# Twelve tap products of 128 rows, loads in row counts of 96 and 128, and a scratch written in whole rows, in a vision transformer with a deformable tokenizer

### What does this kernel compute?

```python
# 64 images of 3 x 84 x 84
h = leaky_relu(batchnorm(conv2d(x, stem_w, stem_b, 4)))          # 96 channels, 21 x 21
offset = conv2d(h, off_w, off_b, 4)                              # 32 numbers at each of 5 x 5 positions
# deform_conv: 16 taps; each samples h bilinearly at its offset position
out = jnp.einsum('bckhw,ock->bohw', sampled, w.reshape(192, 96, 16))
h = leaky_relu(batchnorm(out + b))                               # 25 tokens of 192
h = concat([cls_tok, tokens])                                    # 26 tokens an image
h = h + attn0(layernorm(h))       # 12 heads, q and k normed by head
h = h + ffn0(layernorm(h))        # quantized to integers, 192 -> 768 -> 192
h = h + attn1(layernorm(h))       # scores + q . rel_emb[clip(j - i, -16, 16)]
h = h + moe(layernorm(h))         # 8 experts, 192 -> 768 -> 192, one for each token
```

### Which lines change?

- `dcn`: the channels are kept in 96 rows for three of every four taps; the fourth tap's 96 channels are laid as three blocks of 32 in the rows 96 to 127 of those three. This gives 12 products of 128 rows; the shift has a product of its own, of one row.
- The samples of an image are copied out in four pieces (96 x 300, then three of 32 x 100), those of images 0 and 2 by ScalarE, of 1 and 3 by VectorE.
- The stem weights and first batchnorm constants are loaded in 128 rows in place of 113, the second ones in 128 in place of 97; weights of 97 rows are loaded as 96 and 1.
- The attention weights are loaded after tile 4's positions and the empty slots after tile 8's; head centering (`center_heads`) follows tile 10; expert weights are loaded one expert for every two tiles of the first attention.
- The second fold stands ahead of the first tile's positions; half of the stem's products move behind the next tile's first sample.
- The scratch of the second attention is written as whole rows of 12 x 77 numbers in place of 12 pieces of 51.

```diff
         wmapT = [sb(f"wmapT{u}", [PK, NK, IPT, TAPS, POS], scope=tk) for u in range(2)]
-        samp = sb("samp", [C1 + 1, TAPS, IPT, TOK], scope=tk)
-        prow = [view(hch[C1:C1 + 1], [[1, TAPS * TP]]), view(wdcn[C1:C1 + 1], [[1, TAPS * TP]], D)]
+        samp = sb("samp", [128, SLOTS, IPT, TOK], scope=tk)
+        prow = [view(hch[C1:C1 + 1], [[1, TAPS * TP]]), view(prowx[:], [[1, TAPS * TP]])]
         dleak = sb("dleak", [TT, D], scope=tk)
...
                    (tidx, "tidx"), (wr, "router"), (tokid, "tokid")]
-        NW = len(weights)
+        NW = len(weights) + sum(dst.shape[0] == KC + 1 for dst, _ in weights)
+        NMOE = 2 * E + 2
         quant = [(raw1, "f_w1"), (raw2, "f_w2"), (alw1, "f_aw1"), (alw1c, "f_aw1c"), (alw2, "f_aw2"),
...
         NL = len(late) + 2
-        NQ = IPT * (TOK * H * NREL)
+        RW = H * (TOK + NREL)
+        NQ = TT * RW
         scr = nc.dram_tensor("rel_scratch", [NT, NQ], F32).ap()
...
             sp.dma_start(bn2[:], io["bn2"]).then_inc(dcn_in, 16)
-            sp.dma_start(wdcn[:C1], io["dcn_w"]).then_inc(dcn_in, 16)
-            sp.dma_start(samp[C1:C1 + 1, 0, :, :], io["notcls"]).then_inc(dcn_in, 16)
+            sp.dma_start(wdcn[:], io["dcn_w"]).then_inc(dcn_in, 16)
+            sp.dma_start(notcls[:], io["notcls"]).then_inc(dcn_in, 16)
             sp.wait_ge(pool_const, 1)
...
+            def load_weights():
+                for dst, name in weights:
+                    src = bcast(name, dst)
+                    if dst.shape[0] == KC + 1:
+                        sp.dma_start(dst[0:KC], src[0:KC]).then_inc(S["wt_in"], 16)
+                        sp.dma_start(dst[KC:KC + 1], src[KC:KC + 1]).then_inc(S["wt_in"], 16)
+                    else:
+                        sp.dma_start(dst[:], src).then_inc(S["wt_in"], 16)
             for t in range(NT):
...
                 spread_positions(t)
-            for dst, name in weights:
-                sp.dma_start(dst[:], bcast(name, dst)).then_inc(S["wt_in"], 16)
-            sp.dma_start(xs.rearrange("(j p) d -> j p d", p=128),
-                         bass.AP(io["empty"].tensor, 0, [[0, NS], [ROW, 128], [1, ROW]])).then_inc(S["rows_in"], 16)
+                if t == 4:
+                    load_weights()
+                if t == 8:
+                    sp.dma_start(xs.rearrange("(j p) d -> j p d", p=128),
+                                 bass.AP(io["empty"].tensor, 0, [[0, NS], [ROW, 128], [1, ROW]])).then_inc(S["rows_in"], 16)
...
                 sp.dma_start(ke[u][:, :, TOK:], io["rel_emb"]).then_inc(S["attn_par"], 16)
-            for dst, name in ((w1, "e_w1"), (w2, "e_w2"), (eb2, "e_b2")):
-                sp.dma_start(dst[:], io[name]).then_inc(S["moe_in"], 16)
+            sp.dma_start(eb2[:], io["e_b2"]).then_inc(S["moe_in"], 16)
+            sp.dma_start(w1[KC:KC + 1], io["e_w1"][KC:KC + 1]).then_inc(S["moe_in"], 16)
+            for e in range(E):
+                sp.wait_ge(S["hattn_ready"], 2 * e + 1)
+                sp.dma_start(w1[0:KC, e, :, :], io["e_w1"][0:KC, e, :, :]).then_inc(S["moe_in"], 16)
+                sp.dma_start(w2[:, e, :, :], io["e_w2"][:, e, :, :]).then_inc(S["moe_in"], 16)
...
                     sp.wait_ge(S["se_ready"], t + 1)
-                    sp.dma_start(view(scr[bass.ds(t, 1), :], [[H * NREL, TT], [NREL, H], [1, NREL]], whole=True),
-                                 view(se[u][:], [[TOK + NREL, H], [1, NREL]], TOK)).then_inc(qr_out[u], 16)
+                    sp.dma_start(view(scr[bass.ds(t, 1), :], [[RW, TT], [1, RW]], whole=True),
+                                 view(se[u][:], [[1, RW]])).then_inc(qr_out[u], 16)
                     sp.wait_ge(qr_out[u], 8 * t0 + 16)
...
                         sp.dma_start(rel[u][TOK * i:TOK * i + TOK, :, :],
-                                     view(scr[bass.ds(t, 1), :], [[H * NREL - 1, TOK], [NREL, H], [1, TOK]],
-                                          i * TOK * H * NREL + TOK - 1, whole=True)).then_inc(rel_in[u], 16)
+                                     view(scr[bass.ds(t, 1), :], [[RW - 1, TOK], [TOK + NREL, H], [1, TOK]],
+                                          i * TOK * RW + 2 * TOK - 1, whole=True)).then_inc(rel_in[u], 16)
...
                     if t > 0 or b >= 2:
-                        pe.wait_ge(samp_evac, IPT * t + b - 1)
+                        pe.wait_ge((even_evac, odd_evac)[b % 2], 2 * t + b // 2)
                 for k in range(k0, k1):
...
             def dcn(t):
-                pe.wait_ge(samp_evac, IPT * t + IPT)
+                pe.wait_ge(even_evac, 2 * t + 2)
+                pe.wait_ge(odd_evac, 2 * t + 2)
                 if t > 0:
                     pe.wait_ge(dmax_ready, t)
-                for k in range(TAPS):
-                    n = C1 + 1 if k == 0 else C1
-                    m = mm(dcn_ps, view(samp[:n, k, 0, 0:1], [[1, TT]]), wdcn[:n, k, :], start=(k == 0), stop=(k == TAPS - 1))
+                for k in range(SLOTS):
+                    mm(dcn_ps, view(samp[:, k, 0, 0:1], [[1, TT]]), wdcn[:, k, :], start=(k == 0), stop=False)
+                m = mm(dcn_ps, notcls[:], shift2[:], start=False, stop=True)
                 m.then_inc(dcn_ready, 1)
...
                 if new:
+                    stem(f, 1)
+                    if f == 0:
+                        pe.wait_ge(par_in, 16 * NPAR)
                     turn_stem(f, 0)
...
                 if f + 1 < NT:
+                    if f == 0:
+                        pe.wait_ge(ones_ready, 4)
                     stem(f + 1, 0)
                 if old:
+                    if t == 0:
+                        pe.wait_ge(par_ready, 3)
                     dcn(t)
-                if f + 1 < NT:
-                    stem(f + 1, 1)
             pe.wait_ge(par_ready, 1)
-            pe.wait_ge(ones_ready, 4)
+            pe.wait_ge(ones_ready, 2)
             stem(0, 0)
-            stem(0, 1)
-            pe.wait_ge(par_in, 16 * NPAR)
             front_and_back(-2)
...
             pe.wait_ge(pool_const, 6)
-            pe.wait_ge(par_ready, 3)
             for t in range(NT):
...
+            def sampled(t, b):
+                act.wait_ge(samp_ready, IPT * t + b + 1)
+                nc.scalar.activation(view(samp[:C1, 0, b, 1:2], [[3 * TT, TAPS // 4], [TT, 3], [1, POS]]),
+                                     view(samp_ps[b % 2][:C1, 0:1], [[4 * POS, TAPS // 4], [POS, 3], [1, POS]]), ACT.Copy)
+                for i in range(3):
+                    m = nc.scalar.activation(view(samp[C1:, i, b, 1:2], [[3 * TT, TAPS // 4], [1, POS]]),
+                                             view(samp_ps[b % 2][32 * i:32 * i + 32, 3 * POS:3 * POS + 1], [[4 * POS, TAPS // 4], [1, POS]]),
+                                             ACT.Copy)
+                m.then_inc(even_evac, 1)
             def dcn_out(t):
...
                 f, m = t + 2, t + 1
-                new, mapped = f < NT, 0 <= m < NT
+                new, mapped, old = f < NT, 0 <= m < NT, t >= 0
                 if t > 0:
                     dcn_out(t - 1)
+                if mapped:
+                    distance_x(m, 0)
+                    distance_y(m, 0, 0)
+                    distance_y(m, 0, 1)
+                if old:
+                    sampled(t, 0)
                 if new:
...
                 if mapped:
-                    distance_x(m, 0)
-                    for k in range(3):
-                        distance_y(m, 0, k)
+                    distance_y(m, 0, 2)
                 if new:
...
                     offsets_out(f)
+                if old:
+                    sampled(t, 2)
                 if mapped:
...
-            for u in range(2):
-                for r in range(2):
-                    v.memset(xcol[u][64 * r:64 * r + 1, :, :], 1.0).then_inc(ones_ready, 1)
+            for r in range(2):
+                v.memset(xcol[0][64 * r:64 * r + 1, :, :], 1.0).then_inc(ones_ready, 1)
             dve.wait_ge(stem_in, 32)
-            n = root(bn1[:, 3, :], inv1[:], bnw[:64 + 49, 0:C1], EPS, bn_pow, 0) + 1
+            n = root(bn1[:, 3, :], inv1[:], bnw[:, 0:C1], EPS, bn_pow, 0) + 1
             v.tensor_tensor(inv1[:], inv1[:], bn1[:, 0, :], ALU.mult).then_inc(bn_pow, 1)
...
             def fold_taps():
-                v.tensor_tensor(wdcn[:C1], wdcn[:C1], view(inv2[:C1], [[0, TAPS], [1, D]]), ALU.mult).then_inc(par_ready, 1)
+                v.tensor_tensor(wdcn[:], wdcn[:], view(inv2[:], [[0, SLOTS], [1, D]]), ALU.mult).then_inc(par_ready, 1)
...
                 dve.wait_ge(samp_ready, IPT * t + b + 1)
-                v.tensor_copy(samp[:C1, :, b, 1:TOK],
-                              view(samp_ps[b % 2][:C1, 0:1], [[POS, TAPS], [1, POS]])).then_inc(samp_evac, 1)
+                v.tensor_copy(view(samp[:C1, 0, b, 1:2], [[3 * TT, TAPS // 4], [TT, 3], [1, POS]]),
+                              view(samp_ps[b % 2][:C1, 0:1], [[4 * POS, TAPS // 4], [POS, 3], [1, POS]]))
+                for i in range(3):
```

(86 more changed lines are left out.)

### What does the profiler show before the change?

The page is one execution under the profiler, slowest core; times in us unless marked ns, Lnnn a source line. Parts: engine busy times, 40 slices in busy tenths (PEclk is TensorE's granted clock), DMA queues, the critical chain, the costliest instruction groups (busy, mean ns, idle before and its releaser), DMA issues.

```text
span 1053.7 us, 17173 instructions
## 1 busy us (share of the span) xinstructions
PE 826.9 (78%) x6260; PEld 601.6 (57%) x6261; DVE 669.8 (64%) x1453; ACT 407.9 (39%) x710; POOL 207.1 (20%) x239
## 2 busy tenths in 40 slices
PE   0266999999999999818899445698989966159997
PEld 0143665666666665606767324576677746159997
DVE  1268999999888889326888687356566554313332
ACT  0054554567555565003444356234344332012321
POOL 1011132211123212011010254311121101421111
PEclk9999999999999999957999756558786675569999
DMA  5100000010000000140400000012221220221120
GB/s 147 47 24 16 16 16 16 16 31 17 16 17 16 16 1 16 38 172 29 184 29 29 27 28 28 14 30 34 32 37 29 34 30 1 60 75 53 45 56 9
DMA packets 54365, 40.43 MB, mean 38 GB/s; under 512 B 47035, under 2 KB 50697, under 8 KB 53910
## 3 DMA queue, kind: packets, MB, share of 16 engines
q1 hardware_dynamic: 52099, 35.63, 13.0%
q0 software_dynamic: 1984, 3.85, 1.2%
q10 hardware_dynamic: 228, 0.22, 0.1%
HBM read 31.56 MB, written 12.56 MB: 42 GB/s over the span
## 4 chain that ended last, share of the span: by engine, by line
PE 59%; DVE 16%; DMA 10%; issue 6%; SPq 5%; POOL 2%; ACT 2%; DVEq 0%; POOLq 0%; ACTq 0%
PE psum L566 15%; PE psum L577 6%; PE psum L895 6%; PE psum L646 4%; PE psum L906 4%; DMA rel_scratch<-se 4%; SPq L363 4%; DMA wstem<-in_stem_rows 4%; PE psum L542 3%; PE psum L531 3%; PE psum L795 2%; PE psum L807 2%; PE psum L652 2%; POOL slots_in L508 1%; PE psum L551 1%
## 5 line engine op out<-in xcount | busy, mean ns | idle before, releaser
L566 PE MATMUL psum<-wmapT,hpix 126*96 126x400 f32 x512 | 193.1, 518 | 7.9 <-issue 4.9
L1237 DVE TENSOR_TENSOR wmapT<-wmapT,tentx 126x800 f32<-126x800 f32 (+1 forms) x128 | 147.6, 1153 | 6.5 <-DVE wmapT L1228 0.5
L566 PEld LDWEIGHTS psum<-wmapT,hpix 126*96 126x96 f32 x512 | 78.6, 165 | 81.2 <-issue 73.8
L957 ACT ACTIVATE wmapT<-pall,pixneg 126x800 f32<-126x800 f32 (+1 forms) x128 | 116.7, 952 | 0.0
L415 POOL PARTITION_BROADCAST pall<-wdcn x16 | 46.4, 2898 | 326.4 <-issue 251.3
L577 PE MATMUL psum<-wdcn,samp 96*104 96x192 f32 (+1 forms) x512 | 87.2, 329 | 3.4 <-DVE samp L1241 3.4
L577 PEld LDWEIGHTS psum<-wdcn,samp 96*104 96x104 f32 (+1 forms) x512 | 82.2, 170 | 6.6 <-DVE samp L1241 5.4
L531 PE MATMUL psum<-wstem,xcol 49*126 49x96 f32 x512 | 41.3, 308 | 54.4 <-DVE wstem L1194 45.2
L1228 DVE TENSOR_SCALAR wmapT<-wmapT 126x800 f32<-126x800 f32 (+1 forms) x128 | 81.9, 640 | 0.9 <-ACT wmapT L957 0.9
L531 PEld LDWEIGHTS psum<-wstem,xcol 49*126 49x126 f32 x512 | 35.6, 212 | 66.3 <-DVE wstem L1194 44.8
L927 ACT ACTIVATE leak<-psum 126x384 f32<-126x384 f32 x64 | 27.9, 488 | 116.2 <-PE psum L531 116.2
(11 more groups left out here) (219 smaller groups left out, 1505.5 us busy)
## 6 DMA issues: line engine op xcount, KB each, us to landing
xcol<-in_xcol SPq DMA_DIRECT2D x32, 189.0 KB, 3.3
w<-in_e_w SPq DMA_DIRECT2D x1, 4656.0 KB
w<-in_e_w SPq DMA_DIRECT2D x1, 4608.0 KB
rel_scratch<-se SPq DMA_DIRECT2D x16, 248.6 KB
slots_in<-in_empty SPq DMA_DIRECT2D x1, 3860.0 KB
xg<-slots_in SPq DMA_DIRECT2D x20, 193.0 KB, 2.4
rel<-rel_scratch SPq DMA_DIRECT2D x64, 31.7 KB
wdcn<-in_dcn_w SPq DMA_DIRECT2D x1, 1152.0 KB
```

The costliest lines, as they stand in the source:

```text
L566: m = mm(samp_ps[b % 2][:C1, 0:TAPS * POS], hpix[t % 3][:, b, k, :], wmapT[t % 2][:, k, b, :, :], start=(k == 0), stop=(k == NK - 1))
L957: nc.scalar.activation(wmapT[t % 2][:n, k, b, :, :], pall[t % 2][:n, 0, b, :, :], ACT.Abs, bias=pixneg[:n, 1 + k:2 + k]).then_inc(absy_rea ...
L1237: v.tensor_tensor(w, w, tentx[:n, b, :, :], ALU.mult).then_inc(map_ready, 1)
```

### How fast was the old version?

| | |
|---|---|
| measured time, median of 3 runs | 1056.28 us (1055.71 to 1056.8) |
| profiled execution, its own time | 1055.67 us |
| span of the profiled execution | 1053.7 us |
| TensorE busy (PE) | 826.9 us, 78% |
| VectorE busy (DVE) | 669.8 us, 64% |
| ScalarE busy (ACT) | 407.9 us, 39% |
| GpSimd busy (POOL) | 207.1 us, 20% |
| sampling products (L566) | 512, 193.1 us, 518 ns each |
| tap products (L577) | 512, 87.2 us, 329 ns each |
| evacuations of samples (L1241) | 64, 36.2 us, 566 ns each |
| scratch writes | 16, of 248.6 KB |
| empty slots for the experts | 1 load, 3860.0 KB |

### Did it help?

Faster: a run takes 7.6% less time than it did.

The changed kernel takes 974.21 us (median of 4 runs, 971.23 to 978.5), against 1055.99 us before (4 runs, 1050.58 to 1056.8): a ratio of 0.9239, 95% interval 0.9186 to 0.9291. The forecast was 990 us, 960 to 1015. The profiled execution took 971.23 us, its span is 969.4 us, 84.3 us shorter than before.

The account below looks back on a forecast made before the run. The prediction took TensorE to set the tokenizer's pace and to be nearly full in the second attention. Its terms, 13 - 4 + 27 + 7 + 5 + 18 = 66 us saved, gave 990 us, range 960 to 1015.

Parts of the forecast that it names:

- The start: Before the first tap product: stem weight load in 128 rows saves 27 us, second fold moved ahead saves 7 us.
- The tap products: Tokenizer on TensorE: 26 passes, 4.37 us in place of 5.38, 1.0 us less a tile, 16 us in all, 13 counted.
- the way to a slower kernel: Tokenizer and start: loads block position loads, four pieces stall TensorE 2 us a tile, bytes bind start; about 1062 us; slower 0.02.
- The late loads: Between tokenizer and first attention: last weights loaded in tile 4 and head centering leave the chain, 5 us saved.
- The 4 us counted back: Tokenizer: weights and empty slots now queued between position loads cost 4 us.
- The second attention: Scratch write in about half the time; at most 35.3 us of DVE waits removable, TensorE nearly full, so 18 us saved.

### Why was the prediction right in its range and wrong in its terms?

The main cause of the faster time is transfers that stood on the critical path, not the tap products that give the change its name. Loading three tables (the stem weights and the constants of two batchnorms) in 128 rows in place of 113 and 97 brings the first tap product from 110.40 to 75.73 us by itself, and the kernel from 1050.88 to 1020.71 us. Writing the scratch of the second attention in whole rows by itself shortens that stage from 213.48 to 179.66 us, and the kernel from 1053.16 to 1025.32 us. The whole change saves 84.3 us of span, and a run with everything but the packed tap products and their copies took 974.84 us against 974.21 with them.

**The start: right cause, too small.** The forecast took 27 us off the load of the stem weights, which nothing on TensorE precedes, and 7 us off the second fold, in which VectorE works out the second batchnorm's scale and shift. It put the load in 128 rows at 12 us without a working; the load fell from 39.11 to about 5 us. With the first two tables in 128 rows and nothing else changed the stem began at 10.80 us in place of 45.16. Before the change, the DMA engines were busy from 8 to 40 us like this (stretch, its length, then busy us and count of PE, PEld, DVE, ACT and POOL, then granted clock, share of the 16 DMA engines, GB/s):

```profile
8.00:12.00 4.00, 0.00 (x0) 0.00 (x0) 0.00 (x0) 0.00 (x0) 0.00 (x0) 1.00 0.07 24
12.00:16.00 4.00, 0.00 (x0) 0.00 (x0) 0.00 (x0) 0.00 (x0) 0.00 (x0) 1.00 0.06 26
16.00:20.00 4.00, 0.00 (x0) 0.00 (x0) 0.00 (x0) 0.00 (x0) 0.00 (x0) 1.00 1.02 246
...
36.00:40.00 4.00, 0.00 (x0) 0.00 (x0) 0.00 (x0) 0.00 (x0) 0.00 (x0) 1.00 0.06 24
```

and with all three tables in 128 rows like this:

```profile
4.00:8.00 4.00, 0.00 (x0) 0.00 (x0) 2.68 (x9) 0.00 (x0) 0.00 (x0) 1.00 1.12 213
8.00:12.00 4.00, 1.03 (x10) 1.04 (x12) 2.62 (x11) 0.00 (x0) 0.00 (x0) 1.00 1.11 304
```

A share of 0.06 is one engine of 16 (1/16 = 0.0625). So in the first 8 of these 32 us, and again at their end, the loads ran at 24 to 26 GB/s, as much as one engine's share, while TensorE, VectorE and ScalarE had nothing to do. With 128 rows the share is about 1, at 213 to 304 GB/s. The Trainium skill, page "DMA: Bandwidth & Descriptors", section "Why a DMA increments its semaphore by 16 and not by 1", says that a DMA goes to the largest number of engines, 16 at most, that divides the slowest dimension of both its sides. The trace agrees: 113 and 97 are primes, and the share at 8 to 16 us, with both loads under way, is that of one engine.

The loads also delay one another, as the two queues of the kernel before show (packets, MB, share of 16 engines). The queue q10 is ScalarE's, which carries the stem weights and the first batchnorm's constants; q1 is SyncE's, with all other loads, the 97 rows of the second batchnorm among them. From 8 to 15 us, then from 17 to 31:

```profile
q10 hardware_dynamic: 57, 0.09, 3.3%
q1 hardware_dynamic: 57, 0.09, 3.3%
```

```profile
q1 hardware_dynamic: 913, 2.77, 77.6%
q10 hardware_dynamic: 61, 0.02, 0.9%
```

At first the queues have half of one engine's share each. Then SyncE's loads fill the engines, and in 14 us the stem weights' queue gets only 0.02 MB through. In a run with the packed tap products in the old order, whose second table came in 128 rows and whose tap weights came in 128 rows in place of 96, the stem weights took 26.73 us; no run padded the second table alone. With the first two tables alone in 128 rows, a small load of positions on SyncE's queue took 10.58 us on the chain, and with the third table in 128 rows too it was off it. The remaining 8.7 us between all three tables (75.73) and the whole change (67.00) fit the second fold (8.4 us on the chain before). They are not the packed products', since without these the first tap product starts at 66.09 us. No run moved the fold alone, apart from the other orders, so its share is not shown.

**The tap products: the step that failed.** The forecast let 13 of the 16 us that it saw saved come out of the tokenizer, on the ground that TensorE is the chain there. The stretch from the first to the last tile's tap product gained 4.0 us, and with the packed products alone in the old order a steady tile took 22.61 us, against 22.51 before. The forecast's 1.0 us a tile shrank to 0.23 in these steps. The one-row shift product takes 0.50 us and not two passes of 0.168, and the twelve others 4.12 us and not 4.03, so that 0.76 us is saved. TensorE then waits 0.36 us for the copy of the last image, which grows from 0.57 us to 0.47 + 0.80 us, and the next tile's first sample takes 0.17 us longer. In the old order, ScalarE with half the copies came onto the chain as well. The copy lies exactly between the last sample and the tap products, where 1.05 us of stem products cover it and no more. The forecast had four pieces stalling TensorE only as the way to a slower kernel, at 2 us a tile; they cost less than that, but half of what the products save.

**The late loads: right in direction.** For loading the attention weights in the middle of the tokenizer instead of behind it 5 us were forecast between the stages, and 6.7 were measured. The 4 us counted back for loads queued among the position loads did not come: the tiles behind the weights and behind the empty slots take 22.2 to 22.4 us like the others.

**The second attention: right cause, half the size.** The forecast took 18 of 35.3 us in which VectorE waited for the scratch to be read back, since TensorE seemed nearly full. The write halved as expected (6.66 to 3.21 us), and the stage lost 33.2 us in this pair of executions. In the profiled executions of eight kernels the stage took 207.42 to 213.48 us with the scratch in short pieces (four kernels), 179.66 to 185.26 with whole rows (three), and 197.74 with whole rows written twice. So the gain is 22 to 34 us, above the forecast in every pairing. The step that failed is to take a full TensorE as a limit: it was full because it ran at the low clock much of the time. The busy time by 10 us (columns as above), before:

```profile
722.00:732.00 10.00, 7.05 (x68) 5.47 (x69) 4.76 (x11) 2.41 (x6) 2.19 (x3) 0.83 0.26 40
732.00:742.00 10.00, 9.66 (x66) 7.15 (x67) 5.28 (x17) 4.10 (x8) 1.19 (x3) 0.50 0.19 29
742.00:752.00 10.00, 9.23 (x103) 7.01 (x97) 6.98 (x21) 5.00 (x11) 1.23 (x2) 0.98 0.22 31
```

and after:

```profile
679.00:689.00 10.00, 8.71 (x92) 6.40 (x93) 7.18 (x20) 5.00 (x11) 2.63 (x5) 1.00 0.25 51
```

Before, the granted clock moves between 1.00 (2.4 GHz) and 0.50 (1.2 GHz); in the lines above it falls in the course of 10 us in which TensorE stood still for 2.95. After, it stays at 1.00 from 659 to 719 us, and a group of four records of the 384-column products takes 1.48 us there, where it mostly took 2.82 before. The first 40 us of the stage run at 0.50 before and 0.55 after, so the gain lies behind them. TensorE's busy time in the stage fell by 27.1 us for the same products (181.03 to 153.89); the rest of the 33.2 us is time in which it stood still. With every write made twice, so that the read starts about 1.5 us later, it rose by 15.5 us, and the stage by 17.5. The Trainium skill, page "TensorE: Matmul & The Clock Gate", section "HAM oscillation — how this bites in real kernels", describes a kernel in which the wait for a transfer in every step lets the clock fall, so that each step begins slowly. The trace agrees in part: the mean is 0.69 before and 0.81 after, but the clock does not fall in every tile. No run holds the clock fixed, so how much the shorter wait would have brought without it stays open.

The forecast of 990 us was 16 us too high against 974.21. It counted 5 us too much in the tokenizer, 9 too little at the start and 15 too little in the second attention. That the time lies in the range is owed to the range's 55 us, and a little to errors of opposite sign, more than to the sizes of the terms.

### What carries over to other kernels?

Look at the share of the DMA engines, not only at the landing time: a share of 0.06 while the chain waited was here the sign of transfers that sat on one engine. A few rows of padding in the first two tables (113 to 128, 28.9 us) were worth more here than a quarter of the tap products (about 4 us). A saving on the engine that sets the pace counts only after what must now be done between its products has been fitted into the time that is covered there. Where TensorE looks full, read the granted clock beside it before taking its busy time as a limit, and compare the stage in several executions: the same code took 207.42 to 213.48 us here.

### What I had not expected of the hardware

In the run whose second table was padded from 97 rows to 128, and whose tap weights came in 128 rows in place of 96, another queue's load of 113 rows took 12.4 us less (39.11 to 26.73 us): one queue's transfer was held up by those of another. And with the scratch written twice, a read that starts about 1.5 us later in each tile cost the second attention 17.5 us, most of it as slower products: TensorE was busy 169.41 us in place of 153.89 for the same work.
